# Beta leaves the rows in front of the gate's transposes and comes back on ScalarE; the last residual moves behind the scatters

## The chip, the cores and the metric

One core of a Trainium2 chip runs the kernel. Its engines are TensorE (PE in the profile; PEld is its weight load), VectorE (DVE), ScalarE (ACT), GpSimd (POOL) and SyncE (SP), which here only issues DMAs. Each engine runs its own instructions in order and waits on semaphores for the others. The metric is the device time of one execution in microseconds, the median over several runs.

## The reference

A decoder layer on 4 batches of 512 rows of 256 numbers, cut to what matters:

```python
x = x + self_attention(layernorm(x))            # causal, 16 heads of 16
x = x + cross_attention(layernorm(x), ctx)
tokens = layernorm(x) * gamma + beta
logits = tokens @ gate_weight.T                 # 8 experts
top1 = argmax(logits); rank = place among the tokens of the same expert
keep = rank < 512
dispatch[top1, slot] += tokens * keep           # 8 x 512 slots
h = gelu(dispatch @ wi); expert_out = h @ wo
out = x + softmax(logits)[top1] * keep * expert_out[top1, slot]
```

So `tokens` has two readers: the gate, and the slots that the experts work on. Both need gamma and beta. `x` in the last line is the residual.

## The kernel before, in words

The kernel is written engine by engine. Attention is cut into 8 segments (self and cross attention of 4 batches), each into 4 jobs of 16 slots. Work that belongs to no job is a "fill": a table gives for each fill the slot at which every engine does its part of it. `walk()` yields slots and fills in that order, and each engine goes through the same walk, so that the order on each engine is fixed in the code. The fills that the change touches come after the cross attention of a batch b:

- `fin` (7 parts): the layer norm of the finished rows on VectorE, without beta. Part 6 on VectorE writes `tok`, four products of 128 rows with gamma (line 1173, semaphore `tokg_ready`, one count per product). GpSimd then adds beta to `tok`, row block by row block (line 592, `tok_ready`), and behind that makes the residual `xn + xb` in place, 128 x 1024 (line 595, `res_ready`). SP stores the residual to DRAM (line 466).
- `tT` (2 parts): TensorE transposes `tok` into a PSUM bank, 4 blocks for each half of the 256 columns (`turn`, line 741), and ScalarE moves each half to `xnT` (`move`, line 617).
- `logit`: TensorE multiplies `xnT` with the gate's weights (line 746); VectorE subtracts the maximum and picks the expert (from line 1088). In the last batch VectorE first waits for all of `tok_ready` and does two subtractions of 128 x 1024 that split expert weights, `w_lo` (line 356).
- `rank`: TensorE counts, VectorE makes the slot numbers `sidx` (line 1129), and GpSimd scatters the four blocks of `tok` to `disp` in DRAM (line 600, `d_scat`).

In batches 0 to 2 these fills lie between the scores and the products of the next segments. After the last segment nothing is left to lie beside them.

After the walk SP waits for all scatters, loads the slots of experts 0 and 1 into `dsp` (line 514), and that of expert 2 when TensorE has transposed the first (`t_full`). ScalarE rounds the transposed slots to `x_hi` (line 699), VectorE takes the rest, `x_lo` (line 1207), and a loop over the experts follows. At the end GpSimd gathers each row's expert output, SP reads the residuals back (line 540), and VectorE adds.

`x_hi` and `x_lo` lie in the memory that `xb`, the rows of attention, used before. Results of TensorE pass through two PSUM banks in turn; `full(engine, name)` waits until a named result is in its bank, `moves` says that it was taken out. `d_w` counts the loads of small weights at the start, eight of them.

Of the kernel before, what the change touches and what calls it, by code (L numbers as in the profile page):

```python
# [5 lines left out]
P = 128  # L6
# [13 lines left out]
T = S // P  # L20
# [156 lines left out]

def build(nc, x, ctxT, consts, constb, ones, wqkv, wo, xwq, xwkv, xwo, bq, bk, rows5, gateT, wi, wo_e, out):
    cnt = Counts()
# [5 lines left out]
    with ExitStack() as stack:  # L185
# [29 lines left out]
        bq_sb = sb("bq_sb", [P, C])  # L215
        bk_sb = sb("bk_sb", [P, C])
        rows_sb = sb("rows_sb", [P, 5, D])
        bo_sb = [rows_sb[:, 0, :], rows_sb[:, 1, :]]
# [179 lines left out]
        def _(sp):  # L398
# [46 lines left out]
            def load_rows(b):  # L445
                sp.dma_start(xb[b][:, :, :], x[b].rearrange("(t p) d -> p t d", p=P)).then_inc(d_x[b], 16)

            def load_ctx(b):
                sp.dma_start(ctx_sb[:, :, :], ctxT[b].rearrange("(c p) n -> p c n", p=CK)).then_inc(d_ctx, 16)

            def fill(f, n):
                kind, b = f[0:2]
                if kind in SPLIT_KINDS and n > 0:
                    spill_part(f, n - 1)
                if f == ("vc", B - 1) and n == 1:
                    full(sp, ("vc", B - 1, 1))
                    sp.wait_ge(rot_ready, B * T)
                    for par in range(2):
                        load_wi(par, par)
                        load_wo(par, par)  # L460
                if kind == "vc" and n == 1 and b + 1 < B:
                    full(sp, ("vc", b, 1))
                    load_ctx(b + 1)
                if kind == "fin" and n == PARTS_OF["fin"] - 1:
                    sp.wait_ge(res_ready, b + 1)
                    sp.dma_start(resid[b].rearrange("(t p) d -> p t d", p=P), xn[cnt.norm[f] % 2][:, :, :]).then_inc(d_res[b], 16)

# [15 lines left out]
            sp.dma_start(bq_sb[:, :], bq).then_inc(d_w, 16)  # L483
            sp.dma_start(bk_sb[:, :], bk).then_inc(d_w, 16)
            sp.dma_start(rows_sb[:, :, :], rows5).then_inc(d_w, 16)
            load_ctx(0)
# [32 lines left out]
            for par in range(2):  # L519
                load_slots(par, par)  # L520
            sp.wait_ge(t_full, C)
            load_slots(2, 0)
# [14 lines left out]
            for par in range(2):  # L537
                wait_credit(sp, d_y[par], 8 * E)
            for b in range(B):
                sp.dma_start(rg[:, 4 * b:4 * b + 4, :], resid[b].rearrange("(t p) d -> p t d", p=P)).then_inc(d_rg, 16)  # L540
            for b in range(B):
# [10 lines left out]
        def _(pool):  # L552
# [7 lines left out]
            def add_bias(a, b):  # L560

                f = ("lnx", "lny")[a], b
                pool.wait_ge(xn_ready, (cnt.norm[f] + 1) * T)
                pool.wait_ge(d_w, 16 * 8)
                for t in range(T):
                    ins = pool.tensor_tensor(xb[b][:, t, :], xb[b][:, t, :], bo_sb[a], ALU.add)  # L566
                ins.then_inc(bias_ready, 1)

            def fill(f, n):
                kind, b = f[0:2]  # L570
                if kind == "lnx" and n == 5 and b > 0:
                    add_bias(0, b)
                if f == ("v", 0) and n == 1:
                    add_bias(0, 0)
                if kind == "lny" and n == 5:
                    add_bias(1, b)
                if kind == "qk":
                    moved(pool, f + (n,))
                    pool.tensor_tensor(rot[:, n, :], rot[:, n, :], rs[:, n % 2, :], ALU.add).then_inc(rot_ready, 1)
                if kind in SPLIT_KINDS and n > 0:  # L580
                    k = cnt.split[f + (n - 1,)]
                    pool.wait_ge(mid_ready, k + 1)
                    pool.tensor_tensor(part(f, n - 1, 2), rem32[:, k % 2, :], part(f, n - 1, 1), ALU.subtract).then_inc(lo_ready, 1)  # L583
                if f == ("fin", B - 1) and n == 0:
                    for k in (0, 1):
                        pool.wait_ge(w_hi_ready, k + 1)
                        weights_low(pool, 0, k, wi_lo_ready)
                if kind == "fin" and n == 6:

                    for t in range(T):  # L590
                        pool.wait_ge(tokg_ready, b * T + t + 1)
                        pool.tensor_tensor(tok[:, t, :], tok[:, t, :], bet_sb, ALU.add).then_inc(tok_ready, 1)  # L592

                    k = cnt.norm[f] % 2
                    pool.tensor_tensor(xn[k][:, :, :], xn[k][:, :, :], xb[b][:, :, :], ALU.add).then_inc(res_ready, 1)
                if kind == "rank":
                    pool.wait_ge(idx_ready, b + 1)
                    pool.wait_ge(d_zero, 16 * E)
                    for t in range(T):
                        pool.indirect_dma_start(disp[:, :], bass.IndirectOffsetOnAxis(ap=sidx[:, t:t + 1], axis=0),  # L600
                                                tok[:, t, :], None).then_inc(d_scat, 16)

            for w in walk():
# [10 lines left out]
        def _(act):  # L614
# [11 lines left out]
            def split(f, n):  # L626

                bias = {"kc": bk_sb, "qc": bq_sb}.get(f[0])
                if bias is not None:
                    act.wait_ge(d_w, 16 * 8)  # L630
                if n < PARTS_OF[f[0]] - 1:
# [28 lines left out]
            def fill(f, n):  # L660
                kind, b = f[0:2]
                if f == ("fin", B - 1) and n == 0:
# [3 lines left out]
                    for k in range(4):  # L666
                        weights_high(0, k)
                if kind in ("xT", "yT", "tT"):
                    move(f + (n,), xnT[:, n, :])
                if kind == "oT":  # L670
                    move(f + (n,), attT[:, n, :])
# [28 lines left out]

            act.wait_ge(t_full, C)
            slots_high(0)
            act.wait_ge(count_ready, 1)
# [21 lines left out]
        def _(pe):  # L725
# [103 lines left out]
            def fill(f, n):  # L829
# [4 lines left out]
                if kind == "tT":  # L834
                    turn(f + (n,), lambda t: tok[:, t, n * P:(n + 1) * P], tok_ready, b * T)
                if kind == "oT":
# [8 lines left out]
                if kind == "kc" and n < C:  # L845
                    pe.wait_ge(d_ctx, 16 * b + 16)
                    pe.wait_ge(d_w, 16 * 8)
                    dst = take(f + (n,))
                    filled(product(dst, 2, lambda c: xwkv_sb[:, c, n * P:(n + 1) * P], lambda c: ctx_sb[:, c, :]), f + (n,))
# [108 lines left out]
        def _(dve):  # L958
# [176 lines left out]
            def fill(f, n):  # L1135
# [8 lines left out]
                if kind == "kc":  # L1144
                    dve.wait_ge(d_w, 16 * 8)
                if kind in SPLIT_KINDS and n < PARTS_OF[kind] - 1:
# [19 lines left out]
                if kind == "fin" and n == 6:  # L1166
                    dve.wait_ge(d_w, 16 * 8)
                    if b == 0:
# [37 lines left out]
            def slots_low(par, c):  # L1206
                dve.tensor_tensor(x_lo[:, par, c, :], ps[:, c, :], x_hi[:, par, c, :].bitcast(F32), ALU.subtract).then_inc(t_free, 1)  # L1207

            dve.wait_ge(count_ready, 1)
            for c in range(C):  # L1210
# [88 lines left out]
```

## Time and profile before

| | |
|---|---|
| median of 3 runs | 855.67 us (854.36 to 856.91) |
| profiled execution | 857.4 us, its span 855.4 us |
| TensorE busy | 700.7 us, 82% of the span |
| VectorE | 551.6 us, 64% |
| ScalarE | 416.8 us, 49% |
| GpSimd | 140.3 us, 16% |
| attention | to about 658 us |
| last layer norm, gate, routing, scatters, first slot load | about 658 to 690 us |
| experts | about 690 to 828 us |
| gather and last sum | about 828 to 855 us |

How to read it: the busy shares are means over stages that are limited by different things. In attention TensorE, VectorE and ScalarE work at the same time; between 658 and 690 us hardly two engines do. What a change is worth must be read in the stage where it acts: which wait ends last there. All times are counted from the start of the span.

### The profile page before, as it was taken

How to read it: one execution, taken by the hardware profiler on the slowest of the kernel's cores; microseconds unless marked ns; L12 is line 12 of the kernel's file. 1: busy time of each engine (PE TensorE's matmuls, PEld its weight loads, DVE VectorE, ACT ScalarE, POOL GpSimd, SP SyncE). 2: the span in 40 equal slices, each digit the busy share in tenths (PEclk: the TensorE clock that was granted, in tenths of full speed). 3: DMA queues.
4: the chain of work that ended last, by engine and by line, in shares of the span. 5: the costliest groups of instructions: out<-in, count | busy, mean ns of one | idle time of the engine just before them, and what ended most of it. 6: DMA issues, size and time to landing. Idle time of an engine off the chain costs nothing. (4 is left out here: it accounts for less than half of the span.)

```text
span 855.4 us, 12616 instructions
## 1 busy us (share of the span) xinstructions
PE 700.7 (82%) x4360; PEld 392.6 (46%) x4361; DVE 551.6 (64%) x1338; ACT 416.8 (49%) x848; POOL 140.3 (16%) x145
## 2 busy tenths in 40 slices
PE   5578889989989999987999897889786369999950
PEld 2334445545533433553343233423223268998940
DVE  4387667675688776578867868777732536576543
ACT  1206436545543666433655564466363056586530
POOL 2432022011112201133010111300212400000015
PEclk9779999989979999988999898999797569999985
DMA  9564912921920560456066016740000155285276
GB/s 234 146 122 90 169 41 81 177 66 54 148 41 2 107 117 1 80 111 101 1 113 130 2 37 112 154 168 0 26 26 0 44 204 180 116 285 189 116 243 223
DMA packets 63854, 90.99 MB, mean 106 GB/s; under 512 B 7156, under 2 KB 54772, under 8 KB 61236
## 3 DMA queue, kind: packets, MB, share of 16 engines
q1 hardware_dynamic: 60216, 85.82, 41.4%
q0 software_dynamic: 1536, 4.20, 1.5%
q8 instruction: 32, 0.52, 0.3%
q10 hardware_dynamic: 2048, 0.27, 0.2%
q14 instruction: 22, 0.18, 0.1%
HBM read 62.74 MB, written 27.26 MB: 105 GB/s over the span
## 5 line engine op out<-in xcount | busy, mean ns | idle before, releaser
L1053 DVE TENSOR_REDUCE mx<-ps 128x1 f32<-128x512 f32 (+3 forms) x512 | 282.8, 585 | 135.5 <-PE ps L763 70.2
L624 ACT ACTIVATE prob<-ps 128x512 f32<-128x512 f32 (+3 forms) x512 | 250.4, 519 | 230.6 <-PE ps L782 125.3
L780 PE MATMUL ps<-qst,kst 98*128 98x512 bf16 (+3 forms) x512 | 180.8, 357 | 29.9 <-ACT prob L624 20.8
L760 PE MATMUL ps<-kst,qst 96*128 96x512 bf16 (+3 forms) x512 | 176.6, 360 | 32.0 <-DVE mx L1053 24.2
L780 PEld LDWEIGHTS ps<-qst,kst 98*128 98x128 bf16 x512 | 50.4, 99 | 178.9 <-ACT prob L624 117.1
L796 PE MATMUL ps<-prob,v 128*32 128x512 f32 (+3 forms) x1024 | 122.4, 552 | 4.7 <-ACT pv_sb L691 3.5
L760 PEld LDWEIGHTS ps<-kst,qst 96*128 96x128 bf16 x512 | 52.3, 102 | 69.4 <-DVE mx L1053 39.8
L583 POOL TENSOR_TENSOR parts<-rem,parts 128x512 bf16<-128x512 f32 x32 | 36.9, 1156 | 207.7 <-ACT parts L644 207.7
L782 PE MATMUL ps<-cstb 128*128 128x128 bf16 x256 | 58.3, 228 | 0.0
L763 PE MATMUL ps<-cstb 128*128 128x128 bf16 x256 | 58.1, 229 | 0.0
L746 PE MATMUL ps<-wqkv_sb,xnT 128*128 128x512 f32 (+1 forms) x128 | 50.1, 534 | 2.9 <-issue 1.4
L1220 DVE TENSOR_TENSOR h_lo<-h_all,h_hi 128x256 fp32r<-128x256 f32 (+1 forms) x64 | 31.5, 491 | 32.3 <-ACT h_all L710 32.1
L709 ACT ACTIVATE h_hi<-ps 128x256 fp32r<-128x256 f32 (+1 forms) x64 | 29.3, 458 | 38.0 <-PE ps L915 37.7
L566 POOL TENSOR_TENSOR xb<-xb,rows_sb 128x256 f32<-128x256 f32 x32 | 22.2, 724 | 148.8 <-DVE xn L1012 148.8
L937 PE MATMUL ps<-w_hi,h_hi 128*128 128x256 f32 x160 | 45.9, 287 | 0.7
L915 PE MATMUL ps<-x_hi,w_hi 128*128 128x256 f32 (+1 forms) x128 | 41.7, 326 | 5.0 <-issue 2.8
L937 PE MATMUL ps<-w_lo,h_hi 128*128 128x256 f32 x160 | 45.3, 283 | 0.0
L937 PE MATMUL ps<-w_hi,h_lo 128*128 128x256 f32 x160 | 45.3, 283 | 0.0
L356 DVE TENSOR_TENSOR w_lo<-w_raw,w_hi 128x1024 fp32r<-128x1024 f32 x34 | 43.5, 1281 | 1.3 <-POOL tok L592 1.3
L796 PEld LDWEIGHTS ps<-prob,v 128*32 128x32 f32 x1024 | 20.6, 110 | 45.8 <-issue 24.6
L915 PE MATMUL ps<-x_lo,w_hi 128*128 128x256 f32 (+1 forms) x128 | 40.3, 315 | 0.0
L915 PE MATMUL ps<-x_hi,w_lo 128*128 128x256 f32 (+1 forms) x128 | 40.2, 314 | 0.0
(124 smaller groups left out, 1019.5 us busy)
## 6 DMA issues: line engine op xcount, KB each, us to landing
spill<-parts SPq DMA_DIRECT2D x32, 384.0 KB, 2.9
w_raw<-in_wi SPq DMA_DIRECT2D x10, 1024.0 KB, 6.2
w_raw<-in_wo_e SPq DMA_DIRECT2D x10, 1024.0 KB, 8.5
qst<-spill SPq DMA_DIRECT2D x15, 384.0 KB, 5.4
qst<-spill SPq DMA_DIRECT2D x45, 128.0 KB, 6.3
kst<-spill SPq DMA_DIRECT2D x15, 384.0 KB, 7.8
kst<-spill SPq DMA_DIRECT2D x45, 128.0 KB, 8.4
dsp<-disp SPq DMA_DIRECT2D x11, 512.0 KB, 7.5
```

Of the source, the lines that this page charges most:

```text
L356: eng.tensor_tensor(w_lo[:, par, q], w_raw[:, par, q], w_hi[:, par, q].bitcast(F32), ALU.subtract).then_inc(ready, 1)
L583: pool.tensor_tensor(part(f, n - 1, 2), rem32[:, k % 2, :], part(f, n - 1, 1), ALU.subtract).then_inc(lo_ready, 1)
L624: act.activation(prob[:, kt, h, q0:S], e_bank[n % N_E][:, q0:S], ACT.Exp, scale=SCALE).then_inc(e_done, 1)
L746: mm = pe.matmul(dst, lhsT(c), rhs(c), start=(c == 0), stop=(c == n_chunks - 1))
L760: mm = pe.matmul(dst[:, o:o + w], qst[p][0:SROWS, h, qt * P:(qt + 1) * P], kst[p][0:SROWS, h, 0:w], start=True, stop=True)
L763: mm = pe.matmul(dst[:, o + w - P:o + w], identb, maskqb, start=False, stop=True, skip_group_check=True)
L780: mm = pe.matmul(dst[:, q0:S], kst[p][0:XROWS, h, kt * P:(kt + 1) * P], qst[p][0:XROWS, h, q0:S], start=True, stop=True)
L782: mm = pe.matmul(dst[:, q0:q0 + P], identb, maskkb, start=False, stop=True, skip_group_check=True)
L796: mm = pe.matmul(pv_bank[32 * hh:32 * hh + 32, q0:S], V[PAR[a, b]][:, kt, VS * (GH * g + hh):VS * (GH * g + hh) + 2 * HD], prob[:, kt, hh, ...
L915: mm = pe.matmul(dst, lhsT(c), rhs(c), start=(k == 1), stop=(k == 3 * chunks))
L937: mm = pe.matmul(r_bank[half][:, i * D:(i + 1) * D], lhs[:, n, q], wo_of(rhs, par)[:, n, :], start=(n == 0 and i == 0 and k == 0), stop=(n ...
L1053: i = dve.tensor_reduce(mx[:, JOBS.index(j) % 2, hh, qt:qt + 1], s_bank[k % N_S][:, o:o + w], AX_X, ALU.max)
```

## The change: what it does

The transposes of `tT` take `tok` before beta is added; ScalarE adds beta while it moves the transposed half out of PSUM, where beta is one number per partition (`betT`, a new input of 128 x 2, with a load of its own). GpSimd adds beta to `tok` for the slots only when both halves are transposed, and its scatters wait for that. The residual no longer stands behind the additions: for batches 0 to 2 it is GpSimd's part of `fin`, right after VectorE's four products, and for the last batch it stands behind the four scatters; its store stands behind the loads of slots 0 and 1. ScalarE and VectorE wait for the last residual before they write `x_hi` and `x_lo`. SP waits for each residual's store before it reads it back.

```diff
+            def store_residual(b):
+                sp.wait_ge(res_ready, b + 1)
+                sp.dma_start(resid[b].rearrange("(t p) d -> p t d", p=P), xn[cnt.norm["fin", b] % 2][:, :, :]).then_inc(d_res[b], 16)
...
-                if kind == "fin" and n == PARTS_OF["fin"] - 1:
-                    sp.wait_ge(res_ready, b + 1)
-                    sp.dma_start(resid[b].rearrange("(t p) d -> p t d", p=P), xn[cnt.norm[f] % 2][:, :, :]).then_inc(d_res[b], 16)
+                if kind == "fin" and n == PARTS_OF["fin"] - 1 and b < B - 1:
+                    store_residual(b)
...
+            sp.dma_start(betT_sb[:, :], betT).then_inc(d_w, 16)
...
             for par in range(2):
                 load_slots(par, par)
+            store_residual(B - 1)
             sp.wait_ge(t_full, C)
...
             for b in range(B):
+                sp.wait_ge(d_res[b], 16)
                 sp.dma_start(rg[:, 4 * b:4 * b + 4, :], resid[b].rearrange("(t p) d -> p t d", p=P)).then_inc(d_rg, 16)
...
+            def residual(b):
+                pool.wait_ge(tokg_ready, b * T + T)
+                k = cnt.norm["fin", b] % 2
+                pool.tensor_tensor(xn[k][:, :, :], xn[k][:, :, :], xb[b][:, :, :], ALU.add).then_inc(res_ready, 1)
...
-                if kind == "fin" and n == 6:
+                if kind == "fin" and n == 6 and b < B - 1:
+                    residual(b)
+                if kind == "tT" and n == 1:
+                    for c in range(C):
+                        full(pool, ("tT", b, c))
                     for t in range(T):
-                        pool.wait_ge(tokg_ready, b * T + t + 1)
                         pool.tensor_tensor(tok[:, t, :], tok[:, t, :], bet_sb, ALU.add).then_inc(tok_ready, 1)
-                    k = cnt.norm[f] % 2
-                    pool.tensor_tensor(xn[k][:, :, :], xn[k][:, :, :], xb[b][:, :, :], ALU.add).then_inc(res_ready, 1)
                 if kind == "rank":
+                    pool.wait_ge(tok_ready, b * T + T)
...
+                    if b == B - 1:
+                        residual(b)
...
-                if kind in ("xT", "yT", "tT"):
+                if kind in ("xT", "yT"):
                     move(f + (n,), xnT[:, n, :])
+                if kind == "tT":
+                    act.wait_ge(d_w, 16 * 9)
+                    move(f + (n,), xnT[:, n, :], ACT.Identity, bias=betT_sb[:, n:n + 1])
...
             act.wait_ge(t_full, C)
+            act.wait_ge(res_ready, B)
...
-                    turn(f + (n,), lambda t: tok[:, t, n * P:(n + 1) * P], tok_ready, b * T)
+                    turn(f + (n,), lambda t: tok[:, t, n * P:(n + 1) * P], tokg_ready, b * T)
...
+            dve.wait_ge(res_ready, B)
             dve.wait_ge(count_ready, 1)
```

All waits on `d_w` go from 8 to 9 loads. VectorE's wait for `tok_ready` in front of the two `w_lo` of the last batch stands as it was.

GpSimd's instructions from the last batch's `w_lo` on, first of the kernel before (`tok` with `rows_sb` is beta's addition, `xn` with `xb` the residual, the DMA to `disp` a scatter):

```order
L356 TENSOR_TENSOR w_lo<-w_raw,w_hi 128x1024 [waits w_hi_ready] x2
L592 TENSOR_TENSOR tok<-tok,rows_sb 128x256 [waits tokg_ready] x4
L595 TENSOR_TENSOR xn<-xn,xb 128x1024
L600 DMA disp<-tok,sidx 6144x256 [waits d_zero,idx_ready]
L600 DMA disp<-tok,sidx 6144x256 x3
```

and of the changed kernel in the same place:

```order
L357 TENSOR_TENSOR w_lo<-w_raw,w_hi 128x1024 [waits w_hi_ready] x2
L608 TENSOR_TENSOR tok<-tok,rows_sb 128x256 [waits ring_full1,ring_full0]
L608 TENSOR_TENSOR tok<-tok,rows_sb 128x256 x3
L614 DMA disp<-tok,sidx 6144x256 [waits d_zero,idx_ready,tok_ready]
L614 DMA disp<-tok,sidx 6144x256 x3
L581 TENSOR_TENSOR xn<-xn,xb 128x1024 [waits tokg_ready]
```

The additions now wait for the two banks with the transposes, and the residual has gone from in front of the scatters to behind them.

SP's DMAs at the end of attention, before: the weights of the first experts, the last two residuals, then the slots (`dsp`):

```order
L408 DMA w_raw<-in_wi 128x2048
L411 DMA w_raw<-in_wo_e 128x2048
L466 DMA resid<-xn 128x4x256 [waits res_ready] x2
L514 DMA dsp<-disp 128x4x256 [waits d_scat,ring_full1,ring_full0]
L514 DMA dsp<-disp 128x4x256
L514 DMA dsp<-disp 128x4x256 [waits t_full]
```

and in the changed kernel:

```order
L409 DMA w_raw<-in_wi 128x2048
L412 DMA w_raw<-in_wo_e 128x2048
L452 DMA resid<-xn 128x4x256 [waits res_ready]
L520 DMA dsp<-disp 128x4x256 [waits d_scat,ring_full1,ring_full0]
L520 DMA dsp<-disp 128x4x256
L452 DMA resid<-xn 128x4x256 [waits res_ready]
L520 DMA dsp<-disp 128x4x256 [waits t_full]
```

The last store has moved past two slot loads.

## Rows read from the trace of the kernel before

**Rows 1.** the chain of waits: start in us, us, engine, tile, line, count
```profile
665.40 0.50 DVE tok L1173
...
669.32 1.34 PE ps L741 x5
...
671.42 3.57 PE ps L746 x16
...
675.02 0.20 DVE small L1088
...
685.62 3.86 DMA dsp<-disp
...
691.59 0.61 ACT x_hi L699
```

**Rows 2.** the timeline, last batch: start, us, engine, line, operation, tiles
```profile
669.23 2.35 POOL L595 TENSOR_TENSOR xn<-xn,xb 128x1024 f32<-128x1024 f32 x1
669.30 4.49 DVE L356 TENSOR_TENSOR w_lo<-w_raw,w_hi 128x1024 fp32r<-128x1024 f32 x2 [1.29 <-POOL tok L592]
...
683.14 0.96 POOL L600 DMA_INDIRECT disp<-tok,sidx  x1 [0.30 <-issue]
```

**Rows 3.** single lines: count, ns min/median/max, first and last start
```profile
L356 DVE TENSOR_TENSOR w_lo<-w_raw,w_hi x34: 1212/1218/3354, 669.3 to 819.3; 128x1024 fp32r<-128x1024 f32 x34
...
L566 POOL TENSOR_TENSOR xb<-xb,rows_sb x32: 716/722/740, 33.4 to 477.9; 128x256 f32<-128x256 f32 x32
```

**Rows 4.** the timeline of the third batch, with [idle before]
```profile
607.99 1.65 DVE L1173 SCALAR_TENSOR_TENSOR tok<-xn,scale,rows_sb 128x256 f32<-128x256 f32 x4
...
609.77 1.77 ACT L624 ACTIVATE prob<-ps 128x512 f32<-128x512 f32 x3 [0.61 <-PE ps L780]
...
610.74 0.55 PE L741 MATMUL ps<-cst,tok 128*128 128x128 f32 x2
...
611.65 0.33 PE L741 MATMUL ps<-cst,tok 128*128 128x128 f32 x1 [0.36 <-POOL tok L592]
...
612.33 0.33 PE L741 MATMUL ps<-cst,tok 128*128 128x128 f32 x1 [0.35 <-POOL tok L592]
...
612.81 1.94 PE L796 MATMUL ps<-prob,v 128*32 128x512 f32 x8
```

**Rows 5.** the timeline of the second batch, TensorE
```profile
538.63 0.60 PE L741 MATMUL ps<-cst,tok 128*128 128x128 f32 x4
...
539.38 1.07 PE L796 MATMUL ps<-prob,v 128*32 128x512 f32 x8
```

**Rows 6.** the timeline of the first batch, TensorE's first transposes
```profile
378.77 1.11 PE L741 MATMUL ps<-cst,tok 128*128 128x128 f32 x4 [0.36 <-DVE v L1152]
```

**Rows 7.** ScalarE's groups by shape: busy us, mean ns, idle before
```profile
L617 ACT ACTIVATE xnT<-ps 128x512 f32<-128x512 f32 x24 | 14.3, 598 | 49.9 <-PE ps L741 49.9
...
L639 ACT ACTIVATE parts<-ps,bq_sb 128x512 bf16<-128x512 f32 x8 | 5.5, 687 | 13.7 <-PE ps L746 13.7
```

**Rows 8.** the slot loads, issue to landing over the run
```profile
DMA to landing us min/median/max: 3.9/7.5/9.5
```

**Rows 9.** SP's timeline at the start; one load's landing (last column)
```profile
9.43 0.43 SPq L485 DMA_DIRECT2D rows_sb<-in_rows  x1
...
27.60 0.34 SPq L442 DMA_DIRECT2D spill<-parts  x1
...
rows_sb<-in_rows SPq DMA_DIRECT2D x1, 640.0 KB, 12.2
```

**Rows 10.** stretches: busy us by engine, TensorE's granted clock, DMA share, GB/s
```profile
612.60:616.20 3.60, 3.60 (x15) 0.98 (x14) 1.14 (x2) 1.22 (x3) 1.99 (x1) 0.53 0.18 63
...
690.00:697.90 7.90, 5.71 (x27) 5.32 (x26) 2.14 (x4) 4.22 (x8) 0.00 (x0) 0.50 0.67 249
```

**Rows 11.** the chain at the experts: transposes of slots
```profile
696.67 1.65 PE ps L900 x8
...
725.88 0.87 PE ps L900 x8
```

More of the change, by code:

```diff
@@ L175, in __init__, with build @@
                     self.ring[("ot", job_at(slot, AT_OT))] = len(self.ring)
-def build(nc, x, ctxT, consts, constb, ones, wqkv, wo, xwq, xwkv, xwo, bq, bk, rows5, gateT, wi, wo_e, out):
+def build(nc, x, ctxT, consts, constb, ones, wqkv, wo, xwq, xwkv, xwo, bq, bk, rows5, gateT, betT, wi, wo_e, out):
     cnt = Counts()
@@ L216, in build @@
         bk_sb = sb("bk_sb", [P, C])
+        betT_sb = sb("betT_sb", [P, C])
         rows_sb = sb("rows_sb", [P, 5, D])
@@ L563, in add_bias @@
                 pool.wait_ge(xn_ready, (cnt.norm[f] + 1) * T)
-                pool.wait_ge(d_w, 16 * 8)
+                pool.wait_ge(d_w, 16 * 9)
                 for t in range(T):
@@ L629, in split @@
                 if bias is not None:
-                    act.wait_ge(d_w, 16 * 8)
+                    act.wait_ge(d_w, 16 * 9)
                 if n < PARTS_OF[f[0]] - 1:
@@ L667, in fill @@
                         weights_high(0, k)
-                if kind in ("xT", "yT", "tT"):
+                if kind in ("xT", "yT"):
                     move(f + (n,), xnT[:, n, :])
+                if kind == "tT":
+                    act.wait_ge(d_w, 16 * 9)
+                    move(f + (n,), xnT[:, n, :], ACT.Identity, bias=betT_sb[:, n:n + 1])
                 if kind == "oT":
@@ L846, in fill @@
                     pe.wait_ge(d_ctx, 16 * b + 16)
-                    pe.wait_ge(d_w, 16 * 8)
+                    pe.wait_ge(d_w, 16 * 9)
                     dst = take(f + (n,))
@@ L1144, in fill @@
                 if kind == "kc":
-                    dve.wait_ge(d_w, 16 * 8)
+                    dve.wait_ge(d_w, 16 * 9)
                 if kind in SPLIT_KINDS and n < PARTS_OF[kind] - 1:
@@ L1166, in fill @@
                 if kind == "fin" and n == 6:
-                    dve.wait_ge(d_w, 16 * 8)
+                    dve.wait_ge(d_w, 16 * 9)
                     if b == 0:
@@ L1288 @@
         "gateT": get("L0_ffn_gate_weight").T,
+        "betT": get("L0_ffn_ln_beta").reshape(C, P).T,
         "wi": get("L0_ffn_wi").reshape(E, C, P, I).transpose(0, 2, 1, 3).reshape(E, P, C * I),
```

## The prediction

> **What bounds the kernel now.** I read the chain of waits first, then the timeline around the places it names, then the durations of single lines, and last the clock. On the chain, attention and the eight experts are long runs of work that feed each other; between them lies one stretch without any overlap, from the last batch's layer norm to the first expert, and there every microsecond taken out of the right link comes off the end. The reader is to see its links in [rows 1]: VectorE writes gamma times the normalised rows (`tok`), GpSimd adds beta, TensorE transposes, ScalarE moves the result out of PSUM, TensorE forms the gate's logits, VectorE routes, GpSimd scatters, SP loads the first expert's slots back, ScalarE rounds them. The timeline shows what lies beside the chain: GpSimd's residual and two `w_lo` subtractions of VectorE [rows 2]. The durations of single lines give what those cost when nobody disturbs them [rows 3]. In the other three batches the same steps run inside attention, so there I look only for places at which TensorE waits for them [rows 4 to 6].
>
> **The last batch, step by step.** Before, the first `tok` starts at 665.40 and the five transposes that need its fourth row start at 669.32 [rows 1]: 3.92 us, in which GpSimd adds beta behind VectorE. Now the transposes wait for VectorE alone. Four of its products take 1.65 us in the third batch [rows 4], so the fourth is there at 667.05 and the five transposes, 1.34 us, end at 668.45 instead of 670.66. ScalarE's move gets a bias per partition; such a move of this size takes 687 ns against 598 [rows 7], so the second is done at 669.2, the sixteen gate products begin at 669.3 and, with their 3.57 us [rows 1], end at 672.9. By this path alone VectorE would route 2.1 us earlier than its 675.02.
>
> But VectorE has two `w_lo` to do in front of the routing, and they still wait for beta's additions, which are now queued behind both transposes. GpSimd starts at 668.5 (behind this wait it has only the scatters, which wait for the routing anyway); four additions of 0.72 us that overlap a little [rows 3] end at 671.3. The two subtractions follow. Before, the first was held up by the residual that GpSimd started at 669.23 and took 3.35 us, the second ended 1.14 us later, 4.49 together [rows 2, 3]. Now the residual is elsewhere, so they take 1.22 + 1.14 = 2.36 us and end at 673.7. The routing starts then, not at 672.9: 675.02 - 673.73 = **1.29 us** gained, and 0.8 us of what the transposes gain goes into this new order. Behind the routing everything that is on the chain stays as it was, scatters included.
>
> **The residual behind the scatters.** The fourth scatter is issued at 683.14 and GpSimd is busy with it for 0.96 us; the residual's 2.35 us then end at 686.45 on the old scale [rows 2]. ScalarE now waits for it before the first `x_hi`, and behind that stand all of the expert work of ScalarE, VectorE and TensorE; but the slots come only then, and `x_hi` starts at 691.59 [rows 1]. The cover is 5.1 us, so I cost the wait at nothing; were GpSimd later than that, each microsecond would count in full. On SP the store of the last residual now stands between the loads of slots 0 and 1 and that of slot 2, which waits for the transposes of the first expert anyway. The trace shows no POOL work directly behind a scatter and no store directly behind slot loads. Bounds: nothing at all from the 5.1 us of cover; at the worst the first slot load, 3.86 us to landing [rows 1], lands as late as the slowest of its line, 9.5 [rows 8], which is 5.6 us lost. I take zero, near the low end, since the store is issued after both loads and waits for a GpSimd instruction that ends when they have been issued.
>
> The Trainium skill, "DMA: Bandwidth & Descriptors", section "Queues, rings and completion order", says that SP has one ring on each of the same sixteen engines, and its section "Two DMAs through the same engine are not ordered" that descriptors of one queue start in order. By that rule the store cannot get ahead of the loads and the first load keeps its landing; no run here shows it yet. Without the rule the sum of this step lies between 0 and -5.6 us.
>
> **The third batch.** TensorE's transposes meet GpSimd's additions in attention: two start at 610.74, the third waits 0.36 us and the fourth 0.35 us, and the next big product, `prob` with the values, starts at 612.81 [rows 4]. VectorE's four products start at 607.99 and are done at 609.64, before TensorE gets there. So all four run at once, as in the second batch, where four take 0.60 us and the same product starts 0.75 us after the first of them [rows 5]: here 611.5. The exponentials which the values' product needs end at 609.77 + 1.77 = 611.54 [rows 4]. It starts at 611.6, **1.2 us** earlier, and since ScalarE then waits for TensorE I let this pass to the end of attention.
>
> **The other two.** In the second batch TensorE comes without a wait [rows 5]: nothing. In the first it waits 0.36 us for a bank that VectorE empties behind its `tok` products [rows 6]; those no longer run against GpSimd, so between 0 and 0.36, I take **0.2**. The moved additions now fall beside VectorE's maxima; additions and residual ran beside such maxima before, only in another order, so nothing is charged.
>
> **Small things.** Eight moves cost 0.09 us more each, six of them in attention, where ScalarE mostly sat waiting for TensorE before such a move [rows 7]; the two in the last batch are in the sum above and do not decide. The new load of beta is one more issue of SP at the start, about 0.43 us like its neighbour. That neighbour lands 12.2 us after 9.43, at 21.6, while SP's next issue that matters, the first spill, starts only at 27.60 [rows 9]: hidden under 6 us. SP's waits before the residuals are read back are for stores issued before the experts began.
>
> **Sum.** 1.29 + 1.2 + 0.2 = 2.7 us. The profiled execution took 857.4 us with a span of 855.4; the change would make that 854.7. The runs shown have their median 1.73 us below the profiled one, 855.67, so the forecast is 853.0.
>
> **Rivals.**
> - *The clock comes up sooner.* From 612.6 to 616.2, just after the stalls of the third batch, TensorE was granted about half of its clock (0.53; the level of 1.2 GHz), and again for the first 7.9 us at the start of the experts, after it had waited for the scatters and the slots [rows 10]. Eight products of values took 1.94 us there and 1.07 in the second batch [rows 4, 5]: 0.87 more to gain if the stalls that go were what let the clock fall. Eight transposes of slots took 1.65 us at half clock and 0.87 at full [rows 11]: 0.78 more if the climb falls one step earlier. That gives 851.4. For it: the fall follows the stalls. Against: only 0.7 us of waiting goes from there.
> - *Only the last batch counts.* What the third batch gains is taken back before attention ends, or the clock climbs at the same moment in spite of the earlier start, so that half of a shift of 2.5 us is lost. Then 1.2 to 1.3 us are left: 854.4. For it: TensorE and ScalarE wait for each other by turns there, and a gain at one can fall into a wait on the other.
> - *It does nothing that can be seen.* VectorE's wait for beta, now behind the transposes, eats the whole of it, if the subtractions take the 4.5 us of before again: 671.3 + 4.5 = 675.8, 0.8 us later than now, and with 1.4 us from the other batches 0.6 are left: 855.1. Against it: the residual that held the first subtraction up is gone.
> - *Slower.* The store of 512 KB runs among the two slot loads and the first one, on which TensorE waits with nothing else to do, lands after up to 9.5 us instead of 3.86 [rows 1, 8]: 5.6 lost, 2.7 gained, 858.6. It decides from a landing above 6.6 us on. Against it: the store is issued last of the three.
>
> **Chances.** A measurement of this kernel tells a change from none at about 0.3%, 2.6 us, so anything under 853.1 counts as faster; the forecast lies on that line. Forecast 0.48, itself 852.3 to 853.7, a little more of it below the line (0.27) than above (0.21); sooner clock 0.23; last batch only 0.20; nothing 0.03; slower 0.06. So faster 0.50, same 0.44, slower 0.06. The range takes in the sooner clock and a little more below, and the case of nothing above: 850.9 to 855.6.
>
> **What would show it.** In the profile after, the transposes of the last batch should start some 2 us after the first `tok` and not 4; GpSimd's four additions should start only when TensorE's eighth transpose is done; VectorE's two `w_lo` should last 1.22 us each and routing should follow them without waiting for TensorE; from the first `tok` to routing it should be 8.3 us instead of 9.6. The third batch's transposes should stand without an idle time that ends with GpSimd. The residual should stand right behind the fourth scatter, and `x_hi` should wait for TensorE's transposes of the slots, not for GpSimd. I am wrong if routing still starts over 9 us after the first `tok`, if the first slot load takes over 4.5 us, or if the gap between the third batch's values and the end of attention has grown.

## The result and the profile after

| | before | after |
|---|---|---|
| median | 854.91 us (14 runs) | 847.63 us (14 runs) |
| ratio | | 0.9924, 95% interval 0.9896 to 0.9951 |
| profiled execution, span | 857.4, 855.4 us | 846.07, 844.1 us |
| granted clock of TensorE, mean | 0.906 | 0.915 |

The change is faster by 0.76%, about 6.5 us (4.2 to 8.9). The forecast was 2.7 us. The two profiled executions lie 11.3 us apart, but this number must not be explained: 2.3 us of it arose before the first batch's transposes, where only the load of beta is new, and 5.3 us between the third batch and the last batch's first `tok`, a stretch that takes 43.7 to 43.9 us in nine of the fourteen traces of this document, of either order, and 45.5 to 49.1 in the other five. Single executions of one kernel lie up to 12 us apart (850.97 to 860.92 before, 841.87 to 853.62 after). The stretches have to be read one by one.

The last batch, in the timeline after (start, us, engine, line, operation, tiles, [idle before <- what ended it]):

```profile
655.61 1.67 DVE L1193 SCALAR_TENSOR_TENSOR tok<-xn,scale,rows_sb 128x256 f32<-128x256 f32 x4
656.25 2.42 PE L761 MATMUL ps<-cst,tok 128*128 128x128 f32 x8 [7.97 <-DVE tok L1193]
...
658.77 0.69 ACT L633 ACTIVATE xnT<-ps,betT_sb 128x512 f32<-128x512 f32 x1 [0.17 <-PE ps L761]
658.82 2.77 POOL L608 TENSOR_TENSOR tok<-tok,rows_sb 128x256 f32<-128x256 f32 x4 [8.68 <-PE ps L761]
659.60 3.55 PE L766 MATMUL ps<-gate_sb,xnT 128*128 128x8 f32 x16 [0.93 <-ACT xnT L633]
661.62 2.36 DVE L357 TENSOR_TENSOR w_lo<-w_raw,w_hi 128x1024 fp32r<-128x1024 f32 x2 [4.33 <-POOL tok L608]
663.89 0.18 DVE L1108 TENSOR_REDUCE small<-ps 128x4 f32<-128x32 f32 x1
...
672.50 0.96 POOL L614 DMA_INDIRECT disp<-tok,sidx  x1 [0.30 <-issue]
673.48 2.35 POOL L581 TENSOR_TENSOR xn<-xn,xb 128x1024 f32<-128x1024 f32 x1
674.98 0.93 SPq L520 DMA_DIRECT2D dsp<-disp  x2
675.96 0.51 SPq L452 DMA_DIRECT2D resid<-xn  x1
...
681.11 1.09 ACT L718 ACTIVATE x_hi<-ps 128x512 fp32r<-128x512 f32 x2 [16.55 <-PE ps L920]
```

From the first `tok` to the routing it is 663.89 - 655.61 = 8.28 us; it was 9.62 [rows 1], and 8.33 was forecast. All seven traces that keep the old order in the last batch have 9.62. The gate ends at 663.15 and routing starts at 663.89, when the two `w_lo` are done: the wait that decides is the one on beta's additions, behind the transposes. The two subtractions take 2.36 us together, which were 4.49 beside the residual [rows 2]. The residual stands right behind the scatters and ends at 675.83; `x_hi` waits for TensorE and not for it. In the chain after (start, us, what) the first slot load stands at

```profile
674.98 4.02 DMA dsp<-disp
```

against 3.86 [rows 1]. The store, issued behind both loads, holds them up only a little. In the seven traces that have it there the first load takes 3.93 to 4.02 us to land and the second 5.24 to 5.31; in the seven others it is 3.81 to 3.90 and 4.83 to 4.89. The second load costs nothing here, since it lands at 680.64 and TensorE comes to its transposes at 686.2. The Trainium skill, "DMA: Bandwidth & Descriptors", section "Queues, rings and completion order", says that on each DMA engine descriptors are consumed in ring order. The trace agrees in so far as the first load is held up by 0.16 us only and the second by 0.36.

The third and the first batch after, in the timeline:

```profile
604.25 1.65 DVE L1193 SCALAR_TENSOR_TENSOR tok<-xn,scale,rows_sb 128x256 f32<-128x256 f32 x4
...
607.39 1.06 PE L761 MATMUL ps<-cst,tok 128*128 128x128 f32 x4
...
608.80 1.94 PE L816 MATMUL ps<-prob,v 128*32 128x512 f32 x8
```

```profile
371.88 1.67 DVE L1193 SCALAR_TENSOR_TENSOR tok<-xn,scale,rows_sb 128x256 f32<-128x256 f32 x4
...
374.74 0.75 DVE L1172 TENSOR_TENSOR v<-ps,rows_sb 128x256 f32<-128x256 f32 x2
...
375.54 0.66 PE L761 MATMUL ps<-cst,tok 128*128 128x128 f32 x4
```

In both batches the four transposes run without an idle time before or between them, where TensorE stood three times for 0.35 us [rows 4, 6]. But the third batch's transposes and values take 1.06 and 1.94 us, which is the slow level of the clock (0.60 and 1.07 at the fast one, [rows 5]). In this text half clock or slow means a granted clock of 0.50 (1.2 GHz), full clock 1.00 (2.4 GHz). Here this execution gained little, though the code did what it should.

### The profile page after: what moved, and what is told of

It reads as the page before. It is cut to its first block and busy times, and to the rows that moved or that the text cites. A ratio compares the mean times of both kernels' runs of the same rounds, so it can differ in the third digit from the quotient of the medians.

```text
span 844.1 us, 12631 instructions
## 1 busy us (share of the span) xinstructions
PE 695.0 (82%) x4360; PEld 387.1 (46%) x4361; DVE 547.4 (65%) x1338; ACT 417.0 (49%) x848; POOL 137.2 (16%) x145
## 5 line engine op out<-in xcount | busy, mean ns | idle before, releaser
L357 DVE TENSOR_TENSOR w_lo<-w_raw,w_hi 128x1024 fp32r<-128x1024 f32 x34 | 41.4, 1220 | 4.3 <-POOL tok L608 4.3
```

Source lines behind the costliest of these rows:

```text
L357: eng.tensor_tensor(w_lo[:, par, q], w_raw[:, par, q], w_hi[:, par, q].bitcast(F32), ALU.subtract).then_inc(ready, 1)
```

## The experiments

All ratios are to the kernel before on the same chip, with the 95% interval. Two theories stood against each other: **the stalls alone**, A in the expectations (what goes is the waiting that the trace before shows, 2.7 us, half of it in the last batch), and **stalls and clock**, B (where a stall goes, the half clock that shows behind it goes too, so attention is worth more than the last batch; B1, B2 and B3 differ in the batch that gains). C is a gain at the entry of the experts.

**Only the last batch, and only the other three.** The change is made in the batches of a tuple; the other batches keep the order of before. This switch is used in all kernels with `NEW`.

```diff
+NEW = (3,)          # the other kernel: NEW = (0, 1, 2)
-                if kind == "tT" and n == 1:
+                if kind == "tT" and n == 1 and b in NEW:
...
-                    turn(f + (n,), lambda t: tok[:, t, n * P:(n + 1) * P], tokg_ready, b * T)
+                    turn(f + (n,), lambda t: tok[:, t, n * P:(n + 1) * P], tokg_ready if b in NEW else tok_ready, b * T)
```

> The change in the last batch alone; batches 0 to 2 as before. Theory A (only waits count, as I forecast): the stretch from the last batch's first tok to routing falls from 9.6 to 8.3 us, the kernel gains 1.3 us, ratio about 0.9985. Theory B (most of the measured gain comes from the stalls in attention, through TensorE's clock): the same 1.3 us here, 0.9985, and the rest in the run that changes only attention. Theory C (the last batch's earlier end changes the clock of what follows, the entry of the experts): a gain of 4 us or more here, ratio 0.995 or less.

> The change in batches 0 to 2 alone; the last batch as before. Theory A: 1.4 us gained, ratio 0.998, and the two halves add up to less than the 6.5 us measured. Theory B: 5 us gained, ratio 0.994, at a higher mean granted clock than the kernel before. Theory C: about 1.4 us, 0.998.

Measured: the last batch alone 0.9975 (0.9940 to 1.0010), 2.1 us; attention alone 0.9943 (0.9915 to 0.9972), 4.9 us. The larger part of the gain is in attention, where the forecast had 1.4. The interval of the last batch reaches C's 0.995 too, but from the first transposes of slots to the 800th matmul behind them its trace takes 116.4 us and that of attention alone, with the old last batch, 116.5: no gain at the experts shows. B expected a higher mean granted clock with attention alone; it is 0.911 in the mean of its executions, and 0.911 in the kernel before beside it.

**Only the load of beta.** `NEW = ()`: the ninth small load and its waits, nothing else.

> The kernel before with the load of beta by partitions added at the start (and waited for with the other small weights), and nothing else: nobody reads it. Theories A, B and C: no difference, ratio within 0.997 to 1.003. A rival D, that the load moves the start or the places of the tiles in memory, and so accounts for the rest of the gain: 4 us gained, 0.995.

Measured: 1.0004 (0.9974 to 1.0034). SP issues the load in 0.44 us at 7.98, in front of the rows, and nothing waits for it.

**Batch by batch in attention.** `NEW = (0,)`, `(2,)` and `(1,)`.

> The change in the first batch alone. The three traces with the old attention take 9.1 us on average for sixty matmuls from three before its first transpose, the three with the new one 7.3; without any half clock in it 7.9 against 7.0. Theory B1 (the gain of attention comes from the first and the third batch alike): 1.5 to 2.5 us here, ratio 0.998. Theory B2 (it is nearly all in the third batch): under 0.5 us here. Theory B3 (nearly all in the first): 4 us or more, 0.995.

> The change in the third batch alone. Forecast: 1.2 us, without the clock. Theory B1: 1.5 to 3 us, ratio about 0.9975, and twenty matmuls from just before its first transpose take 4.5 us on average instead of 5.9. B2: 4 us or more, 0.995. B3: under 1 us.

> The change in the second batch alone. Forecast: nothing, since TensorE comes to these transposes without a wait. In the four traces with the new second batch TensorE's clock is at half for 3.4 to 10 us in the hundred matmuls from 30 behind its transposes on, in five of six with the old one not at all; those hundred take 22.4 to 24.8 us against 21.8 to 23.2. If that is the change's doing, the kernel is 0.5 to 2 us slower here, ratio 1.001 to 1.002; if it came by chance, 1.000 and no such stretch.

Measured: first 0.9959 (0.9932 to 0.9986), 3.5 us; third 0.9944 (0.9911 to 0.9977), 4.8 us; second 1.0012 (0.9980 to 1.0044), nothing that can be told. Now the same instructions in each trace. In the third batch I take the twenty matmuls from the score product in front of the first transpose on. Each stretch of the rows that follow begins and ends with the start of a matmul of the same number (us, busy us by engine, TensorE's granted clock, DMA share, GB/s). The third batch alone changed:

```profile
606.55:609.63 3.08, 3.08 (x20) 1.49 (x21) 2.57 (x5) 2.18 (x5) 1.78 (x1) 1.00 0.11 39
```

The first batch alone changed, so the third as before:

```profile
609.61:615.58 5.97, 5.26 (x21) 1.69 (x21) 2.80 (x5) 2.37 (x6) 4.29 (x4) 0.71 0.12 42
```

The whole change:

```profile
606.56:611.78 5.22, 5.22 (x20) 2.06 (x21) 2.66 (x5) 2.32 (x5) 1.77 (x1) 0.56 0.30 101
```

In the unchanged order the stretch takes 5.71 to 5.99 us in all six traces, and the clock is at 0.71 or 0.72 in five of them, 0.57 in the one that takes 5.71. Changed, it takes 3.08 in four traces and 4.76 to 5.30 in four. The products' values show what that is: with the third batch alone changed,

```profile
607.00 0.60 PE L765 MATMUL ps<-cst,tok 128*128 128x128 f32 x4
...
607.75 1.06 PE L820 MATMUL ps<-prob,v 128*32 128x512 f32 x8
```

stand where the whole change has 1.06 and 1.94 (above).

Why the clock is low in only some of the traces is decided ahead of the stretch. In all fourteen it falls 4.7 to 7.9 us before the stretch begins, in or right behind one of two waits of TensorE for VectorE's maxima (1.7 us, then 1.8 to 2.2), and so over 2.3 us before the batch's first product with gamma, ahead of all that the change touches there. In the trace of the changed kernel it was still low when the stretch began at 606.56:

```profile
598.00:600.90 2.90, 0.61 (x2) 0.11 (x2) 2.58 (x12) 0.60 (x1) 0.00 (x0) 1.00 0.00 0
601.00:606.50 5.50, 4.72 (x14) 0.85 (x14) 5.47 (x14) 1.07 (x2) 0.51 (x1) 0.50 0.01 1
```

In the trace of the kernel before it had come up again and fell a second time, behind the stalls:

```profile
609.40:612.75 3.35, 2.22 (x9) 0.77 (x7) 2.63 (x5) 1.74 (x4) 3.35 (x5) 1.00 0.02 2
612.85:616.20 3.35, 3.35 (x14) 0.94 (x14) 1.14 (x2) 1.07 (x3) 1.74 (x1) 0.50 0.19 67
```

In nine traces the clock is up when the stretch begins. It falls again in all five of the old order (5.86 to 5.99 us) and in none of the four of the new (3.08): there the change is worth 2.8 to 2.9 us, and the half clock goes with the stalls. In the other five it is low from the start, and the new order takes 4.76 to 5.30 where the only trace of the old has 5.71: 0.4 to 1.0 us. Means of the traces, old against new: 5.91 and 4.07, 1.8 us gained; if either order met the low clock in five of fourteen executions it would be 2.1, an estimate.

The first batch (60 matmuls from three in front of its transposes) in a trace that keeps its old order, the second batch alone changed:

```profile
374.90 2.61 DVE L1197 SCALAR_TENSOR_TENSOR tok<-xn,scale,rows_sb 128x256 f32<-128x256 f32 x4
...
378.70 0.74 DVE L1176 TENSOR_TENSOR v<-ps,rows_sb 128x256 f32<-128x256 f32 x2
...
379.50 0.66 PE L765 MATMUL ps<-cst,tok 128*128 128x128 f32 x4 [0.86 <-DVE v L1176]
```

Here TensorE waits 0.86 us for the bank and not 0.36 [rows 6]. In the trace before, TensorE ran this place at the slow clock and came half a microsecond later, so the row showed only the rest of the wait. VectorE's products took 2.61 us beside GpSimd's additions and take 1.67 without: 0.94 us, about the wait of 0.86. The granted clock of the 60 matmuls, before:

```profile
377.10:386.66 9.56, 9.20 (x61) 6.07 (x60) 4.53 (x13) 2.83 (x6) 3.26 (x3) 0.64 0.58 119
```

and after:

```profile
374.81:381.79 6.98, 6.58 (x61) 4.57 (x60) 3.48 (x11) 2.90 (x6) 3.95 (x5) 1.00 0.73 156
```

At the full clock it is 7.78 to 7.86 old and 6.99 new, 0.8 us. Over all traces, half clock included, the means are 8.64 and 7.77: 0.9 us.

**Who holds VectorE up in the first batch.** The kernel before, but in the first batch GpSimd's additions wait for all four products.

```diff
-                        pool.wait_ge(tokg_ready, b * T + t + 1)
+                        pool.wait_ge(tokg_ready, b * T + (T if b == 0 else t + 1))
```

> The kernel before, but in the first batch GpSimd's additions of beta wait for all four products of VectorE, so that the two no longer run at the same time; transposes, moves and residuals as before. If the first batch's gain is VectorE's products being held up by GpSimd, VectorE's four take 1.65 us instead of 2.6 and the same sixty matmuls lose 0.9 us as in the changed kernel, although the transposes still wait for beta. If it is the transposes' freedom from beta, or the residual's earlier place, they take as long as before. Time of the kernel: ratio 0.998 in the first case, 1.000 in the second.

Measured: 0.9992 (0.9961 to 1.0023), which cannot tell the two cases apart; the trace does. The products shrink, and the wait moves to the fourth transpose:

```profile
375.40 1.67 DVE L1173 SCALAR_TENSOR_TENSOR tok<-xn,scale,rows_sb 128x256 f32<-128x256 f32 x4
377.15 2.77 POOL L592 TENSOR_TENSOR tok<-tok,rows_sb 128x256 f32<-128x256 f32 x4 [5.88 <-DVE tok L1173]
...
379.05 0.57 PE L741 MATMUL ps<-cst,tok 128*128 128x128 f32 x3
...
379.98 0.33 PE L741 MATMUL ps<-cst,tok 128*128 128x128 f32 x1 [0.35 <-POOL tok L592]
```

The 60 matmuls take 7.43 us at full clock, halfway between 7.82 and 6.99. So it is GpSimd beside VectorE that stretched `tok`, and half of what that gives back is lost to the later additions unless TensorE stops waiting for them. The Trainium skill, "SBUF — State Buffer", section "Who interferes with whom", says that a VectorE instruction with two inputs in SBUF contends with a GpSimd instruction that reads SBUF; 2.61 against 1.67 us agrees.

**`w_lo` in front of beta's additions.** The changed kernel, but in the last batch GpSimd waits for the two subtractions instead of VectorE for the additions.

```diff
+                    if b == B - 1:
+                        pool.wait_ge(wo_lo_ready, 2)
...
-                        dve.wait_ge(tok_ready, B * T)
```

> The changed kernel, but in the last batch VectorE does its two w_lo before GpSimd adds beta to the rows (GpSimd waits for them), so that routing waits for TensorE's gate products alone. All theories: from the last batch's first tok to routing 7.5 us instead of 8.3; 0.8 us less than the changed kernel, ratio about 0.9915 to the kernel before. If VectorE's subtractions still stood on the path, the stretch would stay at 8.3.

Measured: 0.9918 (0.9884 to 0.9952), not to be told from the changed kernel. The trace shows the step:

```profile
662.26 1.67 DVE L1195 SCALAR_TENSOR_TENSOR tok<-xn,scale,rows_sb 128x256 f32<-128x256 f32 x4
...
663.85 2.35 DVE L357 TENSOR_TENSOR w_lo<-w_raw,w_hi 128x1024 fp32r<-128x1024 f32 x2
...
666.25 3.56 PE L768 MATMUL ps<-gate_sb,xnT 128*128 128x8 f32 x16 [0.93 <-ACT xnT L635]
...
669.84 0.19 DVE L1110 TENSOR_REDUCE small<-ps 128x4 f32<-128x32 f32 x1 [3.64 <-PE ps L768]
```

Routing starts 7.58 us after the first `tok`, 0.70 sooner, and now waits for the gate. That is the loss which the prediction put at 0.8 us and charged to the new order.

**TensorE kept busy.** This kernel with 14 idle products of constants in front of the last transposes and 30 behind the ranks, into a bank that nobody reads.

```diff
+            def keep_busy(n):
+                for _ in range(n):
+                    pe.matmul(pv_bank, identb, cstb[:, 0:S], start=True, stop=True, skip_group_check=True)
```

> The run with w_lo first, and with matmuls whose result nobody reads: 14 in front of the last batch's transposes, where TensorE idles 8 us, and 30 behind its ranks, where it idles 13 us for scatters and slots. If the clock follows what TensorE does, the granted clock is 1.0 at the gate's products and at the entry of the experts; the sixteen gate products take 1.9 us instead of 3.6, the first eight transposes of slots 0.9 instead of 1.95, the first twelve products of the experts 1.5 instead of 2.9: 4 to 5 us in all, ratio about 0.987 to the kernel before. If the clock doesn't follow it, the ratio is that of the run with w_lo first, 0.992; if the extra matmuls end late, it is higher.

Measured: 0.9943 (0.9917 to 0.9970), not faster than without. The stretches of the second group, of the idle time behind it and of the first slots:

```profile
666.00:670.50 4.50, 4.50 (x19) 1.66 (x16) 2.09 (x15) 0.00 (x0) 1.03 (x2) 0.50 0.02 4
670.50:674.90 4.40, 4.36 (x20) 1.76 (x18) 0.00 (x0) 0.00 (x0) 3.77 (x4) 1.00 0.33 119
674.90:679.50 4.60, 0.00 (x0) 0.00 (x0) 0.00 (x0) 0.00 (x0) 1.42 (x1) 0.76 0.55 164
679.50:686.00 6.50, 4.28 (x19) 3.92 (x20) 1.29 (x2) 3.03 (x5) 0.00 (x0) 0.50 0.90 241
701.00:704.60 3.60, 2.94 (x14) 2.94 (x14) 0.56 (x2) 1.25 (x3) 0.00 (x0) 0.53 1.10 320
```

The clock came up, fell again while TensorE waited 4.67 us for the slots, and the experts began at half as before. The last row, inside the experts, is new: an idle time of 1.77 us and half clock behind it. From the first transposes of slots to the 150th matmul behind them it is 27.3 us, 3.4 more than the 23.9 of the run without the second batch's change, which has no idle products. The next kernel has larger waits of this kind.

**Busy for longer.** `NEW = (0, 2, 3)` with `w_lo` in front, without idle products, and the same with 30 and 52 of them.

> The change in the first, third and last batch, the second as before, and VectorE's two w_lo of the last batch ahead of beta's additions. If the second batch's change costs 0.5 to 2 us: ratio 0.990 or a little less; if it costs nothing, 0.992, like the run with w_lo first and all batches changed.

> The run without the second batch's change, with 30 and 52 matmuls that nobody reads in the two gaps at the end, in place of 14 and 30: there the extra matmuls ended 5 us before TensorE's next work and the clock fell to half again 2.6 us after the last of them. Now they should last until that work. If the clock is what holds the end of attention and the entry of the experts: gate products 1.9 us instead of 3.6, slot transposes 0.9 instead of 1.95, first twelve expert products 1.5 instead of 2.9, and 3 to 5 us less than the same kernel without them, ratio about 0.987. If the extra matmuls end late, each 0.2 us of delay counts; if the clock doesn't follow them, no difference.

Measured: without them 0.9960 (0.9931 to 0.9989), with them 1.0032 (0.9996 to 1.0069): slower than its twin by 6 us as the ratios have it. The first is less than either case expected, 3.4 us where 6.8 or more were, and no run explains it. In the second, the 30 products in front of the last transposes did not help the gate: its sixteen products took 3.55 us, at half clock again. At the slots the clock did hold, the eight transposes of the first slots run at the full level, and then:

```profile
683.94 1.06 PE L934 MATMUL ps<-cst,dsp 128*128 128x128 f32 x8 [0.35 <-DMA dsp<-disp]
...
690.13 0.57 PE L950 MATMUL ps<-x_hi,w_hi 128*128 128x256 f32 x1 [5.12 <-issue]
...
708.67 0.58 PE L950 MATMUL ps<-x_hi,w_hi 128*128 128x256 f32 x1 [3.50 <-issue]
```

"issue" means that nothing in the profile was waited for. Over the whole run these waits before the experts' products come to (who, for whom, us, times, longest)

```profile
PE ps L950 <- issue: 11.1, 6, 5.1
```

against, after,

```profile
PE ps L935 <- issue: 3.0, 5, 0.8
```

But the additional matmuls are not needed for such a wait. The changed kernel has none, and its second trace (the last experiment) has

```profile
682.93 0.57 PE L935 MATMUL ps<-x_hi,w_hi 128*128 128x256 f32 x1 [3.35 <-issue]
```

in the place of the 5.12 above, where the first trace waits 2.19 us for `x_lo`; its sum is 6.2 us. What these three idle times share is a transfer on a queue that the profile calls "instruction" (q8). It starts in each of them, 2.7 to 2.9 us before TensorE goes on. So I suspect that TensorE waits for its own instructions, that 82 more matmuls and their weight loads shift the places at which these run out, and that the weights' loads slow the transfer (DMA share 0.97 from 684 to 690, but only 0.28 from 705 to 708.6). That is read from these places, not tested. In this trace the two waits outweigh the clock: from the first transposes of slots to the 800th matmul behind them it takes 123.6 us, its twin without idle products 116.9.

**The changed kernel once more**, for the size.

> The changed kernel once more, for the size of the gain. The stretches of the traces add up to 4.0 us (first batch 0.9, third 1.7, last 1.3): ratio 0.9953. The separately timed parts, taken as additive, give 5.6 us (2.2 + 0.3 + 2.8 + 0.4, one standard error of the sum 0.8): 0.9934. The first timing said 6.5 us: 0.9924. If the traces show all of it, the second interval should reach above 0.995 and the two timings together lie near 0.994; if something is missing in them, this one lies at 0.993 or below again. In the profile the first batch's transposes should again start 3.7 us after the first product with gamma, the last batch should again need 8.3 us to the routing, and the third batch should take 3.1 us over its twenty products where the clock holds or 4.8 to 5.3 where it does not.

Measured: 844.99 us against 852.42, 0.9902 (0.9860 to 0.9944). The two timings together give 0.9917, 7.1 us with a standard error of 1.0. Its trace has the last batch at 8.30 us and the third batch's twenty matmuls at 3.08; the first batch's transposes, though, start 5.4 us after the first product and not 3.7, because TensorE came to them at half clock:

```profile
373.24 1.67 DVE L1193 SCALAR_TENSOR_TENSOR tok<-xn,scale,rows_sb 128x256 f32<-128x256 f32 x4
...
378.62 1.06 PE L761 MATMUL ps<-cst,tok 128*128 128x128 f32 x4
```

## Why the prediction was wrong, step by step

It had the sign and the steps of the code right, and a size that was too small: 2.7 us forecast, 6.5 and 8.4 measured. What failed is the price of attention, 1.4 us in the sum; attention alone measured 4.9 (2.4 to 7.3). Its 853.0 lies 5.4 us above the median; 0.8 of that is the kernel before, 854.91 against 855.67 in the runs shown.

- *The last batch, 1.29 us*: right, 9.62 to 8.28 us, and for the reason given; that the new order costs it 0.7 us is shown by the kernel with `w_lo` in front. Its timing alone, 2.1 us (-0.9 to 5.1), neither adds to this nor takes from it.
- *The residual and its store behind the scatters, nothing*: right to 0.2 us; the first load lands in 4.02 us instead of 3.86, and `x_hi` does not wait for the residual.
- *The load of beta and the second batch, nothing*: not contradicted, both alone at 1.00 within 0.3%.
- *The first batch, 0.2 us, between 0 and 0.36*: **this bound failed**. It was read off an idle time of TensorE, and TensorE was late there itself, at half clock. At full clock the wait is 0.86 us and goes entirely; the mean over the traces is 0.9.
- *The third batch, 1.2 us*: **the mechanism is right and the term too small**. The sum put the clock behind the stalls at nothing. Where the clock is up when the transposes begin, it falls behind the stalls in every trace of the old order and in none of the new, and 2.8 to 2.9 us are gained; otherwise 0.4 to 1.0; 1.8 in the mean. The rival with the sooner clock named this with 0.87 us more, at a chance of 0.23, and held against itself that only 0.7 us of waiting goes.

With the sizes from the traces the sum is 1.3 + 0.9 + 1.8 = 4.0 us. The times say more, 7.1 with a standard error of 1.0. One trace per kernel is a thin sample of where the half clock falls: from the start of the sixty matmuls to the end of the twenty it takes 233.0 to 237.5 us in the five traces in which all of attention is changed, and 237.1 to 239.7 in three with none of it changed. The means lie 3.8 us apart, 1.1 more than 0.9 + 1.8, which that spread does not tell from chance. The parts timed alone, if they add, point the same way (least squares over nine kernels, `w_lo`'s 0.7 us taken off: first 2.1, second 0.5, third 2.7, last 0.6, each with a standard error of about 1); they add badly, since the kernel without the second batch gained 3.4 us where these sizes make 6.2. So about 3 us of the gain is not located. More time at full clock is unlikely to be all of it: in the executions of the kernel before, 0.01 of mean granted clock goes with 4.2 us, and the changed kernel's mean over its two timings is only 0.0015 higher (0.9126 against 0.9111 in 108 executions of the kernel before); that is 0.6 us, an estimate with a standard error as large. Either the mean over more executions of those stretches is larger than mine, or something acts in stretches that the change does not touch; no run here decides between them, and I call neither shown.

## What to carry to other kernels

A few stalls of some tenths of a microsecond on TensorE can cost more than themselves: in the third batch 0.7 us of them cost 2.8 where the clock was up when they came. Look at the granted clock in front of them and behind them, price both levels, and expect the gain to come in some executions only. An idle time in one trace understates the wait when the engine that waits was itself slow on its way there (0.36 us in one trace, 0.86 in another): compute when each side would be ready at full speed. And engines that share work on one tile can be pulled apart for little if the second reader takes the missing term elsewhere, as ScalarE's move takes beta here for 0.09 us.

## What the runs showed of the hardware that was not expected

- Idle matmuls bring the clock up (0.50, then 1.00 in the rows above), and it was gone when the slots came. With the 82 it held up to the slots, but that trace lost more in waits called "issue" (11.1 us; the changed kernel without them has 3.0 and 6.2) than the clock gave back.
- The sixteen gate products, 128 x 8 each, ran at half clock in every last batch whose rows are shown (3.55 us; 1.92 in the second batch), even behind 30 idle products.
- An addition on GpSimd directly behind an indirect DMA did not delay it: the last scatter landed 2.41 us after its start, before and after, and the slot loads followed at once.
- A store of 512 KB issued behind two slot loads on SP's queue made the first land 0.1 us later and the second 0.4, in each of seven traces against seven without it.
